# State sums, out-projection order and low parts moved in a hybrid transformer block on eight cores

## The edit

The sums that make the states go to the banks `T`, where the projected v stood, and no longer to `O`, so `values` needs no wait for them. The first state of each pair (slots 0 and 2) is made by GpSimd in one multiplication by a flagged mask that ScalarE writes ahead. The state of slots 1 and 3 is no longer added up on GpSimd: `from_states` adds a product with the u term on TensorE in its place. The out-projection of the own tiles stands before `scores(4)` to `scores(7)`, and one of the groups of decayed scores (8) moves on VectorE behind the residuals. The transposes of the layer norm stand before `values(9)`. Eight `keep_busy` matmuls become three. The parts 5 to 7 stand earlier in TensorE's list. The low parts of hidden groups 0 and 1 are made by GpSimd out of a copy that ScalarE writes to SBUF. A few waits, the others' transposes and the second residual move with these.

```diff
@@ -197,6 +197,7 @@
             return got
 
 
+        flagged, h_whole = sb("flagged", [P, 2, P]), sb("h_whole", [P, 2, 512])
         nslope, nslope_col = sb("nslope", [P, H]), sb("nslope_col", [P, KT])
         decay = sb("decay", [P, H, P])
         q_decay, k_decay, blk_decay = sb("q_decay", [P, KT, P]), sb("k_decay", [P, H]), sb("blk_decay", [P, KT])
@@ -230,7 +231,7 @@
         with nc.sbuf_tensor("q_alone", [P, KT, 2, NQ], F32) as q_alone:
             pass
         h_hi = sb("h_hi", [P, HT, NQ], F32R)
-        x2, xres, v_b = carve(sb("after", [P, HT * NQ]), (3, D), (2, D), (2, P))
+        x2, xres, v_b = carve(sb("after", [P, 5 * D + 2 * P]), (3, D), (2, D), (2, P))
 
 
         q_cos, q_sin = carve(up_f[:].rearrange("p k n -> p (k n)"), (3, OWN), (3, OWN))
@@ -246,7 +247,7 @@
         for n in ("lora_cast ident_in table_in masks_in x_in0 x_in1 x_in2 qkv_in0 qkv_in1 vec_in row_in lora_in up_in dn_in out_in wb_in wo_in table2_in moved_in0 moved_in1 "
                   "y_out0 y_out1 lora_hi lora_lo bias_r sel_r slopes_neg exps_small exps decay_ready qkv_hi qkv_lo "
                   "out_hi out_lo wb_hi wb_lo wo_hi wo_lo scale_ps ab_ps scaled dequantised up_hi up_lo dn_hi dn_lo v_zero r_block "
-                  "ln_chain eps_set variances var_log sd_ready norm_log k_proj q_proj qT_ready kT_ready v_proj v_ready k_tr k_dec q_dec q_alone u_ready state_chain state_aged states_made "
+                  "ln_chain eps_set variances var_log sd_ready norm_log k_proj q_proj qT_ready kT_ready v_proj v_ready k_tr k_dec q_dec q_alone u_ready state_chain state_aged states_made flagged h_whole h_lo0p "
                   "scores_ready probs_ready pv_done o_ready o_hi o_lo attn_out xb0 xb1 xb2 xb3 x1_ready x2_ready x2_own res_free mean_neg xn3_act centred tok_up tok_relu "
                   "qk_b v_b_proj rope_parts q_sq squares_ready p_ready v_bias v_moved norm_chain norm_sq norm_root phase_chain phase_ready diff_dve sin_ready sq_sin "
                   "mix_sums mix_ready v_placed mixed_ready mixed_hi mixed_lo attn_b_out y_ready").split():
@@ -278,7 +279,7 @@
 
         GROUPS = ([(sl, g, h0, 4, P) for g in range(KT) for sl in (0, 1) for h0 in (0, 4)]
                   + [(sl, g, 0, 8, 64) for g in range(KT) for sl in (2, 3)])
-        STATE_SUMS, STATE_FIRST = 6, 7
+        STATE_SUMS = 6
 
         FILLS = [(sl, g, sl * 256, 256) for g in range(KT) for sl in (0, 1)] + [(sl, g, (2 * g + sl - 2) * P, P) for g in range(KT) for sl in (2, 3)]
 
@@ -349,6 +350,7 @@
             return U[i][:, :].rearrange("p (m n) -> p m n", m=2), slice(2 * i, 2 * i + 2), slice(0, OWN)
 
         HIDDEN_GROUPS = {"0": 4, "0o": 2, "1": 4}
+        BY_POOL = 2
 
         def hidden_rest(dve, k, i):
 
@@ -444,13 +446,15 @@
             pool.tensor_tensor(q_dec[:, :, 2 * P:3 * P].rearrange("p g (s q) -> p g s q", s=2),
                                qT[:, :, 2 * P:3 * P].rearrange("p g (s q) -> p g s q", s=2),
                                q_decay[:, :, 0:64].unsqueeze(2).broadcast_to([P, KT, 2, 64]), ALU.mult).then_inc(s["q_dec"], 1)
-            pool.wait_ge(s["state_aged"], 1)
-            pool.tensor_tensor(state[:, 1], state[:, 1], u_own, ALU.add).then_inc(s["states_made"], 1)
+            def first_state(sl, raw, flag):
+                pool.tensor_tensor(state[:, sl], raw, flagged[:, flag:flag + 1, :].broadcast_to([P, KT, P]), ALU.mult).then_inc(s["states_made"], 1)
+
+            pool.wait_ge(s["flagged"], 2)
+            pool.wait_ge(s["state_chain"], STATE_SUMS)
+            first_state(0, raw_oth[:], 1)
             pool.wait_ge(s["out_hi"], 1)
             pool.tensor_tensor(out_lo[:], out_f[:], low(out_hi[:]), ALU.subtract).then_inc(s["out_lo"], 1)
-            pool.wait_ge(s["state_aged"], 2)
-            pool.tensor_tensor(state[:, 2], state[:, 2], cst[:, C_BLOCK:C_BLOCK + P].unsqueeze(1).broadcast_to([P, KT, P]),
-                               ALU.mult).then_inc(s["states_made"], 1)
+            first_state(2, raw_own, 0)
 
             def up_low(i):
                 pool.wait_ge(s["up_hi"], i + 1)
@@ -465,19 +469,27 @@
                 pool.tensor_tensor(wb_lo[:, kt, :], wb_f[:, kt, :], low(wb_hi[:, kt, :]), ALU.subtract).then_inc(s["wb_lo"], 1)
 
             up_low(0)
-            pool.wait_ge(s["state_aged"], 3)
-            pool.tensor_tensor(state[:, 3], state[:, 3], u_oth, ALU.add).then_inc(s["states_made"], 1)
             up_low(1)
             up_low(2)
 
             pool.wait_ge(s["xn1"], 2)
             bias_to(1, xbias[:, 0:2, :], x_own[:], W_BDN)
+            def hidden_low(i):
+                pool.wait_ge(s["h_hi0"], i + 1)
+                pool.wait_ge(s["h_whole"], i + 1)
+                _, ms, cols_ = hidden_group("0", i)
+                pool.tensor_tensor(h_lo_own[:, ms, :], h_whole[:, i, :].rearrange("p (m n) -> p m n", m=2), low(h_hi[:, ms, cols_]),
+                                   ALU.subtract).then_inc(s["h_lo0p"], 1)
+
             up_low(3)
-            for i in range(3):
-                down_low(i)
+            down_low(0)
+            hidden_low(0)
+            down_low(1)
+            hidden_low(1)
+            down_low(2)
             pool.wait_ge(s["xn1o"], 1)
+            down_low(3)
             wb_low(0)
-            down_low(3)
             wb_low(1)
             pool.wait_ge(s["x1_ready"], 3)
             pool.wait_ge(s["xn2"], 2)
@@ -575,6 +587,8 @@
             for g in range(KT):
                 ins = act.activation(q_decay[:, g, :], cst[:, C_POS:C_POS + P], ACT.Exp, scale=nslope_col[:, g:g + 1])
             ins.then_inc(s["exps_small"], 1)
+            for flag in range(2):
+                act.activation(flagged[:, flag, :], cst[:, C_BLOCK:C_BLOCK + P], ACT.Copy, scale=cst[:, C_FIRST + flag:C_FIRST + flag + 1]).then_inc(s["flagged"], 1)
 
             def weights_high(i):
                 act.wait_ge(s["dequantised"], i + 1)
@@ -593,9 +607,8 @@
                     ins = act.activation(state[:, sl, g, :], state[:, sl - 1, g, :], ACT.Copy, scale=blk_decay[:, g:g + 1])
                 ins.then_inc(s["state_aged"], 1)
 
-            act.wait_ge(s["state_chain"], STATE_FIRST)
+            act.wait_ge(s["states_made"], 1)
             aged(1)
-            act.activation(state[:, 2], raw_own, ACT.Copy, scale=cst[:, C_FIRST:C_FIRST + 1]).then_inc(s["state_aged"], 1)
             act.wait_ge(s["xb0"], 2)
 
             def attended(i):
@@ -619,13 +632,19 @@
             act.wait_ge(s["tr1"], 1)
             for kt in range(KT):
                 act.activation(xT_hi[:, kt, 0:OWN], features(O[0])[:, kt, :], ACT.Copy).then_inc(s["hi1"], 1)
+            def hidden_whole(i):
+                ps, _, _ = hidden_group("0", i)
+                act.activation(h_whole[:, i, :], ps, ACT.Relu).then_inc(s["h_whole"], 1)
+
             hidden("0", 0)
             weights_high(3)
+            hidden_whole(0)
+            weights_high(4)
             hidden("0", 1)
-            weights_high(4)
             attended(2)
             attended(3)
             weights_high(5)
+            hidden_whole(1)
             hidden("0", 2)
 
             act.wait_ge(s["v_proj"], 2)
@@ -834,7 +853,7 @@
             blocks = cst[:, C_BLOCK:C_BLOCK + P].unsqueeze(1).broadcast_to([P, KT, P])
 
             def sums(sl):
-                return O[sl // 2][:, (sl % 2) * D:(sl % 2) * D + D].rearrange("p (g n) -> p g n", g=KT)
+                return T[sl // 2][:, (sl % 2) * D:(sl % 2) * D + D].rearrange("p (g n) -> p g n", g=KT)
 
             def states_sums(pair, u, raw):
 
@@ -865,10 +884,6 @@
             states_sums(0, u_own, raw_own)
             states_sums(1, u_oth, raw_oth)
             assert st.n == STATE_SUMS
-            st.wait(dve)
-            st.done(dve.scalar_tensor_tensor(out=state[:, 0], in0=raw_oth[:], scalar=cst[:, C_FIRST + 1:C_FIRST + 2], in1=blocks,
-                                             op0=ALU.mult, op1=ALU.mult))
-            assert st.n == STATE_FIRST
             for i in range(4, 8):
                 decayed(i)
             part(2)
@@ -890,23 +905,20 @@
 
 
             dve.wait_ge(s["xb0"], 2)
-            decayed(8)
             for t in range(2):
                 residual(t)
                 statistics("x1_ready", x1[t], t, t + 1)
-            inverse_std(2, range(2), lambda: decayed(9))
+            inverse_std(2, range(2), lambda: decayed(8))
             normalise("1", x1, range(2))
-            decayed(10)
-            decayed(11)
+            for i in range(9, 12):
+                decayed(i)
             split_lo("1", KT, slice(0, OWN), features(O[0]))
             part(3)
             dve.wait_ge(s["dn_in"], 16)
             part(4)
-            hidden_rest(dve, "0", 0)
             part(5)
             attended_low(2)
             attended_low(3)
-            hidden_rest(dve, "0", 1)
             part(6)
             residual(2)
             statistics("x1_ready", x1[2], 2, 3)
@@ -936,9 +948,8 @@
                 dve.wait_ge(s["variances"], TILES_NORMALISED[4 + t])
```

(52 more changed lines are left out.)

## What the kernel has to compute

```python
x = x + attn_a(layernorm(x))     # linear attention in blocks, with a decaying state S
x = x + ffn(layernorm(x))        # 4-bit weights with scales, plus low rank; relu between
x = x + attn_b(layernorm(x))
x = x + ffn(layernorm(x))        # the same weights

def body(S, xs):                                   # attn_a, one block of tokens, each head
    scores = einsum('bhid,bhjd->bhij', qb, kb) * intra_decay
    o_intra = einsum('bhij,bhjd->bhid', scores, vb)
    o_inter = einsum('bhid,bhde->bhie', qb * q_decay, S)
    S_new = blk_decay * S + einsum('bhjd,bhje->bhde', kb * k_decay, vb)
    return S_new, o_intra + o_inter

def dequant4bit(q, scale):
    return (q - 7.5) * repeat(scale, 64, axis=1)
```

## Where the time went without the edit

| What | before |
|---|---|
| median time of 2 runs | 99.8 us (99.59 to 100.01) |
| time of the profiled execution | 99.76 us |
| its span on the slowest core | 97.6 us (all cores 96.6 to 97.6) |
| PE busy | 89.3 us (91%), 872 matmuls |
| DVE busy | 68.5 us (70%), 167 instructions |
| ACT busy | 50.6 us (52%), 121 instructions |
| POOL busy | 42.4 us (43%), 41 instructions |
| granted clock of TensorE | 1.0 in all slices |
| chain that ended last, by engine | PE 70%, DVE 14%, POOL 4%, DMA 3%, ACT 3%, issue 2% |
| low part of an activation, 128x512, on DVE (L358) | 685 ns each, 10 of them |
| low part of a down weight, 128x512, on POOL (L461) | 1288 ns each, 4 of them |
| `keep_busy` and other products of L1076 with cst | 8.6 us in 56 passes |

### Its profile

The page is one execution under the profiler, slowest core; times in us unless marked ns, Lnnn a source line. Parts: engine busy times, 40 slices in busy tenths (PEclk is TensorE's granted clock), DMA queues, the critical chain, the costliest instruction groups (busy, mean ns, idle before and its releaser), DMA issues.

```text
span 97.6 us, 2204 instructions; the slowest of 8 cores (96.6 to 97.6 us)
## 1 busy us (share of the span) xinstructions
PE 89.3 (91%) x872; PEld 78.6 (80%) x872; DVE 68.5 (70%) x167; ACT 50.6 (52%) x121; POOL 42.4 (43%) x41
## 2 busy tenths in 40 slices
PE   0998999999989999999996999999999997999980
PEld 0428869979748868999995987999999995999970
DVE  0388785998889798859999684797999356344200
ACT  5035989999934322364746154555799325224000
POOL 7000799979778845065559406700691000000000
PEclk9999999999999999999999999999999999999999
DMA  1969999984004000000000010000000000000011
GB/s 25 237 206 274 324 305 384 416 250 159 3 0 117 0 0 0 7 0 0 0 0 7 0 44 10 0 0 0 10 0 0 0 7 0 0 0 7 0 54 54
DMA packets 3034, 7.08 MB, mean 72 GB/s; under 512 B 464, under 2 KB 1360, under 8 KB 2768
## 3 DMA queue, kind: packets, MB, share of 16 engines
q1 hardware_dynamic: 3024, 6.94, 23.2%
HBM read 6.54 MB, written 0.26 MB: 70 GB/s over the span
## 4 chain that ended last, share of the span: by engine, by line
PE 70%; DVE 14%; POOL 4%; DMA 3%; ACT 3%; issue 2%; DVEq 0%; POOLq 0%
PE bank L1060 5%; PE bank L1062 5%; PE bank L1061 5%; PE quad L1491 4%; PE bank L1265 4%; PE bank L1076 4%; DMA xin<-x 3%; PE quad L1228 3%; PE quad L1462 3%; PE bank L1274 3%; PE bank L1205 2%; PE bank L1070 2%; DVE dn_f L808 2%; PE quad L1102 2%; PE quad L1060 2%
## 5 line engine op out<-in xcount | busy, mean ns | idle before, releaser
L1060 PE MATMUL bank<-dn_hi,h_hi 128*128 128x256 f32 x40 | 11.5, 288 | 0.9 <-POOL dn_lo L461 0.9
L1062 PE MATMUL bank<-dn_lo,h_hi 128*128 128x256 f32 x40 | 11.2, 279 | 0.0
L1061 PE MATMUL bank<-dn_hi,h_lows 128*128 128x256 f32 x40 | 11.2, 279 | 0.0
L408 POOL TENSOR_TENSOR qkv_lo<-qkv_f,qkv_hi 128x256 fp32r<-128x256 f32 x6 | 6.7, 1148 | 7.8 <-ACT qkv_hi L524 7.8
L358 DVE SCALAR_TENSOR_TENSOR h_lows<-quad,h_hi 128x512 fp32r<-128x512 f32 x10 | 6.8, 685 | 4.1 <-ACT h_hi L617 4.1
L617 ACT ACTIVATE h_hi<-quad 128x512 fp32r<-128x512 f32 x10 | 5.8, 597 | 7.2 <-PE quad L1062 3.6
L507 ACT ACTIVATE rs_t<-mv,eps 128x2 f32<-128x2 f32 (+1 forms) x7 | 2.1, 295 | 13.0 <-DVE mv L759 4.3
L1076 PE MATMUL bank<-cst 128*128 128x128 f32 (+1 forms) x56 | 8.6, 289 | 0.0
L1060 PEld LDWEIGHTS bank<-dn_hi,h_hi 128*128 128x128 f32 x40 | 7.5, 188 | 1.2 <-POOL dn_lo L461 1.1
L294 DVE TENSOR_TENSOR attending<-quad,decay 128x512 f32<-128x512 f32 x12 | 7.6, 683 | 1.0 <-PE bank L1265 0.6
L1076 PEld LDWEIGHTS bank<-cst 128*128 128x128 f32 x56 | 7.4, 196 | 0.6 <-issue 0.3
(11 more groups left out here) (217 smaller groups left out, 270.4 us busy)
## 6 DMA issues: line engine op xcount, KB each, us to landing
up_f<-up_q SPq DMA_DIRECT2D x1, 1024.0 KB, 11.8
dn_f<-dn_q SPq DMA_DIRECT2D x1, 1024.0 KB, 13.8
qkv_f<-wqkv SPq DMA_DIRECT2D x2, 384.0 KB, 6.4
attending<-lora SPq DMA_DIRECT2D x1, 768.0 KB, 8.5
xin<-x SPq DMA_DIRECT2D x2, 256.0 KB, 3.4
qkv_f<-wb SPq DMA_DIRECT2D x1, 512.0 KB, 6.7
row<-rows SPq DMA_DIRECT2D x1, 448.0 KB, 12.2
cst<-table SPq DMA_DIRECT2D x1, 320.0 KB, 6.7
```

Source lines behind the costliest of these rows:

```text
L408: pool.tensor_tensor(qkv_lo[:, kt, c0:c1], qkv_f[:, kt, c0:c1], low(qkv_hi[:, kt, c0:c1]), ALU.subtract).then_inc(s["qkv_lo"], 1)
L1060: pe.matmul(ps, a_hi, b_hi, start=start, stop=False)
L1061: pe.matmul(ps, a_lo, b_hi, start=False, stop=False)
L1062: return pe.matmul(ps, a_hi, b_lo, start=False, stop=stop)
```

## On the chip

Run time went up by 3.2%.

The changed kernel takes 102.92 us (median of 11 runs, 102.66 to 104.0), the kernel before took 99.86 us beside it (10 runs, 99.34 to 100.5). The ratio is 1.032, 95% interval 1.028 to 1.0361. The profiled execution took 103.01 us; its slowest core has a span of 101.1 us, all cores 99.7 to 101.1 us, at a granted clock of 1.0 (0.997 on one core). Medians and ratios are over a kernel's fast executions; a few slow ones, over 1.5% above its fastest and mostly at a lower granted clock on some core (down to 0.84, at 107.87 us), are left out.

What follows compares the result with a forecast made beforehand. TensorE, busy nearly throughout, was taken to set the time between the attentions. Up start 0.0 to -0.2, wait -0.9, state products +0.3, new GpSimd waits +0.1 gave about -0.6 us: 99.2 us, range 98.2 to 100.1.

Steps and rivals of the forecast that it cites:

- TensorE's wait of 0.9 us for the last low part of the down weights should go: Behind the up products: VectorE sheds two low parts of 0.69 us and gets scales earlier, so TensorE saves 0.9 us.
- the first attention ends at most 0.2 us earlier: Around the states: two fillers (0.71 us) and VectorE's 0.59 us operation go, longer from_states groups offset; 0.2 us at most.
- the first residual is 0.8 us earlier: After the first attention: others' scores go behind the out-projection, so the first residual starts about 0.8 us earlier, at 32.3 us.
- VectorE has three groups of decayed scores left behind the normalised tiles where it had two: Before the up products: 1.9 us of groups instead of 1.28 us, so they start at about 38.5 us as before.
- the state products cost 0.35 us in each own group and 0.3 us in the third tile: In from_states on TensorE: own groups grow from four passes to six, about 0.35 us each; third tile some 0.3 us.
- GpSimd's gaps hold the added 2.6 us, just: On GpSimd: its list takes about 2.6 us more, which its idle gaps just hold.
- The prediction's strongest case for the other side: GpSimd feeds low parts late; TensorE waits two or three times, about 1.3 us beyond the gains; 100.5 us.

## Review

### Why the prediction was wrong

The prediction was 99.2 us with a range of 98.2 to 100.1; the kernel took 102.92 us. The main cause of the measured outcome is two moves in the lists of TensorE and VectorE behind the first FFN's last weight part, to which the prediction gave no term at all. With only these two put back, the changed kernel took 100.73 us (ratio 1.0114 instead of 1.032); with only these two made in the kernel before, it took 102.36 us (ratio 1.0275).

- Step: TensorE's wait of 0.9 us for the last low part of the down weights should go, since VectorE sheds two low parts of 0.69 us ahead of it and gets its scales earlier. This step failed, and it was the largest term. The wait grew to 1.7 us, and even with the two list moves taken back it was 0.8 us. The low part hangs on weight part 7, whose last step VectorE does behind the third tile's residual and normalisation, and that residual waits for TensorE's out-projection of the third tile (0.51 us of idle time on VectorE ahead of it). What VectorE shed became idle time there. The part came 0.65 us later than before the change, not earlier: 0.37 us are the later start of the up products, 0.22 us the longer state group that stands ahead of the out-projection. With the two low parts put back on VectorE the last low part of the down weights came at the same time, and the kernel took 103.16 us, ratio 1.036 against 1.032, with overlapping intervals.
- Left out, TensorE's list: two down blocks (6 matmuls, about 0.7 us) and the others' transposes (0.24 us) moved from ahead of that wait to behind it. Ahead of it they had filled time in which TensorE had nothing else to do in its list; behind it they add 0.9 us, and the idle time grows by as much. Moreover the high and low split of the others' transposed tile stands ahead of the second residuals in VectorE's list, as it did before. So the first of them, which could start as soon as tile 0 was summed, had to wait for the others' transposes and came 2.4 us later than before the change. With this list alone put back the kernel took 100.91 us. The TensorE page of the Trainium skill ("TensorE: Matmul & The Clock Gate", in "Step-by-step: what each phase is for") says that matmuls stay in program order and only weight loads are pulled ahead; by that rule nothing behind the longer wait could slip in, and the trace agrees, with 1.68 us of idle time on PE.
- Left out, VectorE's list: the second residual of tile 1 stands behind the normalisation of tile 0. The chain from the first residual to the second tile's normalisation went from 4.05 to 4.61 us, with 0.41 us of idle time for ScalarE's inverse square root in each tile. With this list alone put back the kernel took 101.89 us. With both put back it took 100.73 us, so the two gains overlap.
- Step: the first attention ends at most 0.2 us earlier, and the first residual is 0.8 us earlier because the others' scores go behind the out-projection. The out-projection started 0.96 us earlier, but the first residual only 0.17 us. The attention did not end earlier: its last state product ended 0.37 us later. Two fillers went, and `values` started 0.5 us earlier, but VectorE's next scores, which wait behind it, started only 0.1 us earlier, so TensorE waited 0.8 us for them where it had waited 0.4 us. On top of that came the added state products. Without these, and with both lists put back, the first residual came 0.65 us earlier than before the change, so most of the forecast gain was there and was spent on them.
- Step: VectorE has three groups of decayed scores left behind the normalised tiles where it had two, and the up products wait for the last of them, so they start as before. The mechanism was right: before and after, the up products start 0.15 us behind the end of the last group. The size was off by what the step above lacked: the normalised tiles came 0.2 us earlier and not 0.8 us, the third group costs 0.6 us, and the up products started 0.37 us later.
- Step: the state products cost 0.35 us in each own group and 0.3 us in the third tile, of which only the last 0.3 us stood in the sum. An own group grew by 0.22 us, two of them put the first residual back by 0.44 us, and the fillers that went did not cover that. In all, leaving out the added products, with both lists put back, brings the projections 0.73 us forward and the time from 100.73 to 100.13 us (ratio 1.003), so they are what the rest of the change costs.
- Step: GpSimd's gaps hold the added 2.6 us, just. Right: behind the first attention TensorE waited for GpSimd only for that last low part. The prediction's strongest case for the other side, a GpSimd that feeds too late at 100.5 us, named the wrong engine: there GpSimd itself had idled 2.18 us, waiting for ScalarE and, through it, for VectorE's weight part.

### What to carry to other kernels

In this kernel, work ahead of a wait that ended late was free, and behind it the same work cost its full time, so look at every item that a diff carries across a `wait_ge`, even when no instruction is added or removed. When two tiles go through a latency chain on an in-order engine, issue the same step of both tiles before the next step; tile after tile left 0.41 us of idle time per tile here. Before work is moved off an engine, look for a wait of that engine between the work and what you want earlier: if it waits there for another engine, as VectorE did for TensorE's out-projection, the move gives nothing.

### What the runs showed of the hardware

Two things were not expected.

A tiny operation of VectorE can last as long as a GpSimd operation beside it. In the kernel before, `r_turned` is 64 elements per partition made of two inputs in SBUF. Its row and that of GpSimd in the timeline of the kernel before:

```profile
52.35 1.27 POOL L461 TENSOR_TENSOR dn_lo<-dn_f,dn_hi 128x512 fp32r<-128x512 f32 x1
52.39 1.31 DVE L926 SCALAR_TENSOR_TENSOR r_turned<-vec,cst 128x64 f32<-128x64 f32 x1
```

In the changed kernel, where GpSimd was idle at that time:

```profile
53.72 0.22 DVE L938 SCALAR_TENSOR_TENSOR r_turned<-vec,cst 128x64 f32<-128x64 f32 x1
```

It took 1.30 to 1.31 us on all eight cores before and 0.22 us on all eight in the changed kernel. The page "SBUF — State Buffer" of the Trainium skill ("SBUF: two separate sides") says that a VectorE operation with two SBUF inputs and a GpSimd operation that reads SBUF take a shared pair of ports by an exclusive lock for the whole instruction; the rows agree, as the short operation ends 0.08 us after the long one. In the kernel before the 1.1 us lay off the critical path: VectorE waited for TensorE again (0.65 us) ahead of the next residual.

Taking away a filler ahead of a product may give back little of its recorded time. VectorE's first decayed scores of the second half start 0.82 us behind the start of `values` in the kernel before and 1.22 us behind it in the changed one, though `values` has the same products in both. So of the 0.7 us of the two removed fillers little was left: `values` started 0.5 us earlier and VectorE's operation 0.1 us. A cause was not isolated; VectorE's operation waits for the scores too, and with the fillers gone these end right ahead of `values`. The page "Perfetto Trace Analysis" of the Trainium skill ("Tensor Engine Instruction (MATMUL, LD_WEIGHTS)") says that the end times of TensorE's instructions are estimated from their size and a delay; the starts of dependent instructions on other engines are the surer measure, and they moved by 0.1 us.
